# Two-field layers of a ranking tower: eight products per 2x2 block scheme, or seven

## The edit

The layers Wn1, Wn2 and Wa1 each take two operands (fields, or pairs) to a 2x2 block form: two operands by two halves of k, against weights of two halves of k by two halves of m. Seven products of quadrants (4 m tiles, 4 k tiles, 512 samples: 48 matmuls) are formed in place of eight, over sums and differences of blocks. For Wa1 each product is taken once for each half of the 2048 inputs. Sums of weight quadrants are made by accumulating DMAs from GpSimd's queue onto the piece in SBUF, for Q5 of the first layer by VectorE. Sums of operand blocks, and the sums of products that don't stay in a PSUM bank, are made by VectorE. Q5 of the first layer (BY_HALVES) runs over two halves of the samples, 256 columns each. Fields are gathered half a field at a time, turned by four VectorE transposes of 128x1024 each, and kept unsplit; the split of the next product's operand happens while one product runs. Wa2 and Wo2 run over the halves of their m tiles, the remaining rows are turned by TensorE transposes into free banks and added by VectorE. Weight pieces are now 2 m tiles by 4 k tiles, still 512 KB, in 7 raw slots. x0 is turned four k tiles at a time, the second four after the first quarter of P1.

```diff
-UNIT_WEIGHTS = [0, 0, 1, 1, 2, 3, 2, 3, 4, 5, 6, 7]
+P1, P2, Q5, Q6, Q7, P4, Q3 = range(7)
+STAGE_ENTRY = [0, 7, 14]
+BY_HALVES = 2
+STAGE_HALVES = [1, 1, 2]
+OZ, Z, TOP = 28, 32, 40            # entries: 28 quadrant products, Wo1, Wa2 and Wo2, top
+QUARTERS_OF = [4] * OZ + [8] * (Z - OZ) + [4] * (ENTRIES - Z)
+LOADED = {P1: (0, 0), P2: (1, 0), Q7: (0, 1), Q3: (1, 1)}
+ADDED = {Q5: (0, 1), Q6: (1, 1), Q7: (1, 1), P4: (1, 0)}
+TURNS_AT = {1: (1, 1, 7, 7), 2: (15, 16, 19, 23), 3: (24, 27, 28, 32), 4: (36, 40, 44, 47),
+            5: (55, 56, 59, 60), 6: (95, 99, 103, 107), 7: (111, 112, 117, 119)}
...
 # GpSimd
+            def add_quadrant(n, split):
...
+                    pool.wait_ge(w_lo, split + 1)
+                pool.dma_start(raw_piece(slot), quadrant_rows(8 * matrix_of(e) + 4 * mh + 2 * h, kh),
+                               accum_op=ALU.add).then_inc(w_sum[slot], 16)
...
 # ScalarE, at each quarter t of each entry e
+                    if t and t % 2 == 0:
+                        split_w(t // 2 + 1)
+                    for kk in range(2):
+                        if m == split_at[kk] and 2 <= e + 1 < ENTRIES:
+                            split_x(e + 1, kk)
...
+                    if t:
+                        evacuate(t - 1)
+                    if t > 2:
+                        activate_later(t - 3)
...
 # VectorE, at each quarter t of each entry e
+                    if t:
+                        evacuate(t - 1)
+                        combine(t - 1, (P2, Q3) if t < FIRST[3] else (Q3,))
+                    if t > 1:
+                        combine(t - 2, (Q7,) if t < FIRST[3] else (P2, Q7))
+                    if t and t % 2 == 0:
+                        split_w(t // 2 + 1)
+                    for kk in range(2):
+                        if m == split_at[kk] and 2 <= e + 1 < ENTRIES:
+                            split_x(e + 1, kk)
...
+                    for slot, at in TURNS_AT.items():
+                        for i in range(4):
+                            if at[i] == t:
+                                turn(slot, i)
+                    for at, key, i in SUMS:
+                        if at == t:
+                            operand_sum(*key, i)
...
+                V_.transpose(XR[:, SLOT_BUF[slot], :, b:b + 128].rearrange("p k (g b) -> p g k b", b=32),
+                             staging(slot, h)[:, 1024 * (i % 2):1024 * (i % 2 + 1)]
+                             .rearrange("p (g h k) -> p g k h", g=4, k=KT)).then_inc(turned, 1)
...
 # TensorE
+            keep_running(IDLE_PRODUCTS)                # 28 products of the identity
...
+            for e in range(OZ):
...
+                if e == BY_HALVES:
+                    for i in range(2):
+                        pe.wait_ge(x_lo, x_done(e, i))
+                        for m in range(4):
...
+                            mm = product(bank0 + m, t // 2 % 2, t % 2, x0, i == 0, True, None, half_batch(i))
...
+                    product(bank0 + m, t // 2 % 2, t % 2, x0, fresh, last_half(e), x_there if m == 0 else None)\
+                        .then_inc(quarter, 1)
...
-                    last = nc.tensor.matmul(PS[:, m, P * b:P * (b + 1)], tile[:, m, :],
-                                            ident[:, :].bitcast(FP32), start=False, stop=False)
+                    turn = nc.tensor.transpose(PS[:, bank_of(k % 4), P * b:P * (b + 1)], tile[:, k, :],
+                                               ident[:, :].bitcast(FP32))
```

More of the change, by code:

```diff
@@ new lines, with half_batch, stage_of, product_of @@
+FIRST = [sum(QUARTERS_OF[:e]) for e in range(ENTRIES + 1)]
+QUARTERS = FIRST[ENTRIES]
+PIECES = QUARTERS // 2 + 1
+DENSE_K = 8 * KT + TOP1_PIECES
+def half_batch(i):
+    return slice(256 * i, 256 * i + 256)
+def stage_of(e):
+    return 0 if e < 7 else 1 if e < 14 else 2
+def product_of(e):
+    s = stage_of(e)
+    return (e - STAGE_ENTRY[s]) // STAGE_HALVES[s]
+def half_of(e):
+    s = stage_of(e)
+    return (e - STAGE_ENTRY[s]) % STAGE_HALVES[s]
+def last_half(e):
+    return half_of(e) == STAGE_HALVES[stage_of(e)] - 1
@@ new lines, in entry_of, with matrix_of, raw_slot @@
+def entry_of(s, j, half=0):
+    return STAGE_ENTRY[s] + j * STAGE_HALVES[s] + half
+def matrix_of(e):
+    return stage_of(e) + half_of(e)
+LOADED = {P1: (0, 0), P2: (1, 0), Q7: (0, 1), Q3: (1, 1)}
+ADDED = {Q5: (0, 1), Q6: (1, 1), Q7: (1, 1), P4: (1, 0)}
+R_SLOT = 4
+R_PIECES = [2 * e + h for s in range(3) for j in (P2, Q7, Q3) for half in range(STAGE_HALVES[s])
+            for e in [entry_of(s, j, half)] for h in range(2)]
+def raw_slot(n):
+    if n >= 2 * OZ:
+        return (n - 2 * OZ) % 7
+    if n in R_PIECES:
+        return R_SLOT + R_PIECES.index(n) % 3
+    s, half = stage_of(n // 2), half_of(n // 2)
+    return 2 * (half if s == 2 else s) + n % 2
@@ new lines, with x_done @@
+RAW_LOADED, W_SUMMED = {}, {}
+_loads, _sums = [0, 0, 16, 16, 0, 0, 0], [0] * 7
+for _n in range(PIECES):
+    _j, _slot = product_of(_n // 2) if _n < 2 * OZ else None, raw_slot(_n)
+    if _j is None or _j in LOADED:
+        _loads[_slot] += 16
+    RAW_LOADED[_n] = _loads[_slot]
+    if _j in ADDED and _n // 2 != entry_of(0, Q5):
+        _sums[_slot] += 16
+        W_SUMMED[_n] = _sums[_slot]
+def x_done(e, kk):
+    return 4 * e + 2 * kk + 2 if e < 2 else 8 + 2 * (e - 2 - sum(e >= i for i in KEPT_X)) + kk + 1
@@ L144, in dlrm_tower @@
+        raw_in = [sem(f"raw_in{r}") for r in range(7)]
+        w_sum = [sem(f"w_sum{r}") for r in range(7)]
         w_hi, w_lo = sem("w_hi"), sem("w_lo")
[L145 to L150, removed]
+        x_hi, x_lo = sem("x_hi"), sem("x_lo")
@@ new lines, in operand_place, with out_place @@
+        def operand_place(s, j, half):
+            if s == 2:
+                return {Q5: (2 + half, 4), Q6: (4 + half, 0), Q7: (6 + half, 0), Q3: (4 + half, 4)}[j]
+            one, two, s1 = ((0, 1, (2, 4)) if s == 0 else (3, 2, (1, 4)))
+            return {P1: (one, 0), P2: (one, 4), Q5: s1, Q6: (one, 0), Q7: (two, 0), P4: (two, 4), Q3: (one, 4)}[j]
+        def out_place(s, which):
+            one, two = ((2, 3), (1, 0), (2, 3))[s]
+            return {"C11": (one, 0), "C12": (one, 4), "C21": (two, 0), "C22": (two, 4)}[which]
@@ L184, in _, with load @@
[L184 to L191, removed]
+            def load(n):
+                slot = raw_slot(n)
+                sp.dma_start(raw_piece(slot), quadrant_rows(*block_rows(n))).then_inc(raw_in[slot], 16)
@@ new lines, in load_after @@
+            def load_after(n, split):
+                sp.wait_ge(w_lo, split + 1)
+                load(n)
+            load(0)
+            load(1)
+            for b in range(BT):
+                sp.wait_ge(x0_in[b], 16)
+            load(2)
+            load(3)
+            for h in range(2):
+                sp.dma_start(raw_piece(2 + h), quadrant_rows(4 + 2 * h, 0)).then_inc(raw_in[2 + h], 16)
+            load(8)
+            for h in range(2):
+                sp.wait_ge(t1_sum, h + 1)
+                load(14 + h)
@@ L193, in _ @@
+            last = PIECES - 1
+            sp.wait_ge(w_lo, last - 6)
+            sp.dma_start(WR[:, raw_slot(last), :],
+                         weights[DENSE_K:DENSE_K + 1, :, :].rearrange("o p c -> p (o c)"))\
+                .then_inc(raw_in[raw_slot(last)], 16)
             sp.wait_ge(y_ready, 1)
@@ new lines, in add_piece @@
+            def add_piece(s, j, h, half=0):
+                e = entry_of(s, j, half)
+                before = None if j == Q7 else entry_of(s, {Q5: P1, Q6: Q5, P4: Q6}[j], half)
+                add_quadrant(2 * e + h, None if before is None else 2 * before + h)
+            pool.wait_ge(rows1_ready, 1)
+            for h in range(2):
+                gather_half(1, h)
+            pool.wait_ge(setup_done, 1)
+            gather_half(2, 0, range(4))
+            for j in (Q6, Q7):
+                for h in range(2):
+                    add_piece(0, j, h)
@@ new lines, in _ @@
+            gather_half(2, 0, range(4, 8))
+            for h in range(2):
+                add_piece(0, P4, h)
+            gather_half(2, 1)
+            for h in range(2):
+                gather_half(3, h)
+            gather_half(4, 0)
+            for j in (Q5, Q6, Q7):
+                for h in range(2):
+                    add_piece(1, j, h)
+            gather_half(4, 1)
+            for h in range(2):
+                add_piece(1, P4, h)
+            pool.wait_ge(sums, sum_done(1, S4, 0, 1))
@@ new lines, in _ @@
+            pool.wait_ge(x_lo, x_done(entry_of(1, Q7), 1))
+            for h in range(2):
+                gather_half(5, h)
+            for half in range(2):
+                for h in range(2):
+                    add_piece(2, Q5, h, half)
+            pool.wait_ge(turned, turned_count(5, 1))
+            gather_half(6, 0)
+            for j in (Q6, Q7, P4):
+                for half in range(2):
+                    for h in range(2):
+                        add_piece(2, j, h, half)
```

(151 more changed lines are left out.)

675 lines of the change are left out of this document (424 added, 251 removed), and 3 rows, old and new, of the table slot.

## The program it belongs to

```python
e = stack([tbl_f[ids[:, f]] for f in range(8)], axis=1)            # 512 x 8 x 1024
t  = tanh(relu(e[:, not_idx] @ Wn1 + bn1) @ Wn2 + bn2)             # two fields
iv = e with the fields not_idx replaced by t
def pair_fuse(pairs, W1, b1, W2, b2):                              # W1 is 2048 x 1024
    v = concatenate([iv[:, pairs[:, 0]], iv[:, pairs[:, 1]]], -1)
    return relu(v @ W1 + b1) @ W2 + b2
and_out = pair_fuse([[0, 1], [2, 3]], Wa1, ba1, Wa2, ba2)          # two pairs
or_out  = pair_fuse([[4, 5]], Wo1, bo1, Wo2, bo2)                  # one pair
z = (and_out.sum(1) + or_out.sum(1) + sum of the remaining fields of iv) / count
h = relu(concatenate([z, dense_ctx]) @ W_top1 + b_top1)            # 1040 x 512
h = relu(h @ W_top2 + b_top2)
y = h @ W_top3
```

## Baseline

| what | before |
|---|---|
| device time, median of 3 | 597.98 us (597.95 to 599.14) |
| span of the profiled execution (first to last instruction) | 594.9 us |
| mean granted TensorE clock in it | 0.994 |
| PE busy | 578.7 us (97%), 2532 matmul records |
| PEld (weight loads, beside PE) | 477.7 us (80%) |
| DVE busy | 292.8 us (49%) |
| ACT busy | 222.6 us (37%) |
| POOL busy | 164.7 us (28%) |
| DMA | 87.07 MB, mean 146 GB/s |

### One profiled run, no edit

How to read it: one execution, slowest core, us unless ns; L and a number is a source line. 1 busy time by engine, 2 the same in 40 slices (tenths; PEclk the granted TensorE clock), 3 DMA queues, 4 the chain that set the end, 5 groups by cost and what they waited for, 6 DMA issues and landing times.

```text
span 594.9 us, 8039 instructions
## 1 busy us (share of the span) xinstructions
PE 578.7 (97%) x2532; PEld 477.7 (80%) x2533; DVE 292.8 (49%) x465; ACT 222.6 (37%) x337; POOL 164.7 (28%) x152
## 2 busy tenths in 40 slices
PE   3999999999999999999999999999999997999998
PEld 3788888888888888888888888888888887988685
DVE  6866567666332765666223998652333121033321
ACT  2655555655344323332221444233343211044333
POOL 3433233333000533243001333466545440000000
PEclk9999999999999999999999999999999998999899
DMA  6544444444333544444233343569999996023300
GB/s 225 171 126 147 159 134 140 152 158 126 106 104 107 168 146 129 141 150 128 94 106 123 107 158 119 191 203 254 255 256 254 255 260 176 1 71 107 110 37 0
DMA packets 25767, 87.07 MB, mean 146 GB/s; under 512 B 4337, under 2 KB 4593, under 8 KB 25746
## 3 DMA queue, kind: packets, MB, share of 16 engines
q1 hardware_dynamic: 14754, 53.11, 27.0%
q0 software_dynamic: 10560, 33.56, 22.4%
q10 hardware_dynamic: 432, 0.11, 0.1%
HBM read 86.77 MB, written 0.00 MB: 146 GB/s over the span
## 4 chain that ended last, share of the span: by engine, by line
PE 78%; DMA 17%; DVE 2%; issue 1%; POOL 1%; ACT 0%; ACTq 0%; DVEq 0%; POOLq 0%
PE PS L485 74%; DMA V<-table,rows_rest 16%; PE PS L547 3%; PE PS L576 1%; POOL V L220 1%; DMA gathered<-identity 1%; PE PS L563 1%; DVE W L409 0%; PE PS L583 0%; POOL gathered L209 0%; DVE turned L347 0%; DVE gathered L351 0%; DVE X L404 0%; ACT V L298 0%; DVE turned L398 0%
## 5 line engine op out<-in xcount | busy, mean ns | idle before, releaser
L485 PE MATMUL PS<-X,W 128*128 (+1 forms) x2400 | 546.7, 390 | 1.3 <-DVE X L428 1.2
L485 PEld LDWEIGHTS PS<-X,W 128*128 128x128 f32 x2400 | 451.4, 188 | 96.4 <-DVE W L409 1.4
L209 POOL DMA_INDIRECT gathered<-table,rows x112 | 108.6, 970 | 275.6 <-DVE turned L398 253.8
L409 DVE TENSOR_TENSOR W<-w_raw,W 128x1024 fp32r<-128x1024 f32 x101 | 122.1, 1209 | 98.6 <-ACT W L237 89.0
L237 ACT ACTIVATE W<-w_raw 128x1024 fp32r<-128x1024 f32 x101 | 106.7, 1056 | 164.1 <-PE PS L485 131.9
L414 DVE TENSOR_TENSOR X<-PS,X (+1 forms) x52 | 36.0, 692 | 168.0 <-ACT X L250 168.0
L398 DVE STREAM_TRANSPOSE turned<-gathered 128x256 f32<-128x256 f32 x112 | 68.2, 647 | 1.2
L248 ACT ACTIVATE PS<-PS,col (+1 forms) x44 | 29.1, 662 | 105.1 <-PE PS L485 90.3
L220 POOL DMA_INDIRECT V<-table,rows_rest x32 | 51.8, 1618 | 42.2 <-DMA V<-table,rows_rest 40.7
L241 ACT ACTIVATE X<-turned 128x256 f32 (+1 forms) x112 | 45.1, 414 | 34.9 <-DVE turned L398 29.4
L404 DVE TENSOR_TENSOR X<-turned,X 128x256 f32 (+1 forms) x112 | 42.4, 420 | 0.1
(11 more groups left out here) (53 smaller groups left out, 45.7 us busy)
## 6 DMA issues: line engine op xcount, KB each, us to landing
w_raw<-weights SPq DMA_DIRECT2D x101, 512.0 KB
gathered<-table,rows POOLq DMA_INDIRECT x112
V<-table,rows_rest POOLq DMA_INDIRECT x32
gathered<-ints SPq DMA_DIRECT2D x1, 84.0 KB, 2.1
gathered<-identity ACTq DMA_DIRECT2D x1, 64.0 KB
V<-table,rows POOLq DMA_INDIRECT x4, 5.6
V<-dense_t SPq DMA_DIRECT2D x1, 32.0 KB, 3.3
V<-w_dense SPq DMA_DIRECT2D x1, 32.0 KB, 3.3
```

The lines of the kernel that those rows point to most:

```text
L209: pool.indirect_dma_start(gathered[:, c % STAGE, :], None, table_quarters, bass.IndirectOffsetOnAxis(ap=rows[:, c // GROUPS, c % GROUPS:c ...
L409: V_.tensor_tensor(W_f[:, slot, 1, :], w_raw[:, slot, :], W_f[:, slot, 0, :].bitcast(FP32), ALU.subtract).then_inc(w_lo, 1)
L485: last = nc.tensor.matmul(PS[:, bank, :], w_of(slot, ws, k), x(xs, k), start=start and k == 0 and n == 0, stop=stop and k == k_tiles - 1 a ...
```

## Expected

The prediction took TensorE to bound the kernel almost everywhere: 598 - 43.7 - 9.7 + 7 + 10, about 561.5 us, brought to 560 us by small dense-part gains. It expected 548 to 583 us, with chance 0.92 of faster.

## On the chip

The edit saved 8.3% of the run time.

The changed kernel took 547.86 us (median of 4 runs, 545.71 to 550.86) against 597.97 us (median of the three runs above and one more), a ratio of 0.917 (95% interval 0.9134 to 0.9206). The profiled spans are 547.1 and 594.9 us, 47.8 us apart.

A forecast was written before the change was run, and what follows sets the result against it.

The forecast's parts named there:

- 192 matmuls less: Wn1 and Wn2 lose 48 matmuls each, Wa1 96; at 0.2278 us each, 43.7 us less on TensorE.
- remaining rows by transposes: 64 identity records of 15.5 us give way to transposes, priced by 32 at the start (5.8 us): 9.7 us less.
- dense part: Small gains in the dense part, bringing the sum from about 561.5 us to 560 us.
- Q5 of the first layer in halves: 96 matmuls of 256 columns, if paced by a 188 ns weight load, take 18.0 us against 10.9: 7 us more.
- waits between the products: 5 us of stalls in nearly full two-field layers, 5 us at the start where turns precede P2's weight splits.
- VectorE's nearly full order: In a two-field layer of about 76.5 us, VectorE has some 72 us of work in a fixed order.
- The weight sums fit into a product's time: Accumulating four 512 KB transfers took 12.32 us, so one weight sum should fit within a product's 10.9 us.
- The strongest way to the other side: Weight sums and VectorE's fixed order make TensorE wait 2.3 us in each of 28 quadrant products: 64 us, about 609 us.

## Afterwards

### Why the prediction was right in its direction and too cautious in size

The main cause of the 50 us is what was forecast: TensorE bounds the kernel, and seven products instead of eight leave out 192 matmuls. With an eighth product put back they cost 43.5 us (the span against that of a run that likewise had no long wait, less the 1.3 us by which their waits differ); the forecast was 43.7. The terms around it, in us of the profiled spans:

| term | forecast | measured | from |
|---|---|---|---|
| 192 matmuls less | -43.7 | -43.5 | one product put back |
| remaining rows by transposes | -9.7 | -11.7 | 15.5 us busy to 3.8; put back alone |
| dense part | -1.5 | -4.4 | put back alone |
| Q5 of the first layer in halves | +7 | +1.3 | 12.2 us busy where 48 full matmuls take 10.9 |
| waits between the products | +10 | +6.9 | 10.0 us, less the 3.1 us that the kernel before waited for rows |
| slow clock after a wait | none | +1.5 | clock 0.50 and 0.77 for 2 us each |
| second half of x0 turned inside the first product, which starts 0.45 us earlier | none | +1.3 | 1.7 - 0.45 |
| sum | -38 | -48.6 | spans: -47.8 |

Four sizes were wrong, and the first did most. P2 and Q5 below are the second and the third of the seven products.

- The halves of Q5 (its 512 samples taken in two passes of 256 columns) were priced at 7 us by taking the weight load's record, 188 ns, for the pace of a matmul of 256 columns. Measured: 48 of them in 6.01 us, 0.125 us each. 48 loads of 188 ns would be 9.0 us, so they overlap, and a pace can't be read from the record. The Trainium skill, "TensorE: Matmul & The Clock Gate", section "LDWEIGHTS (loading the stationary operand)", gives the columns divided by 1.2 in ns, for 128 columns an estimate of 107 ns; the measured pace of 125 ns is in keeping with that, while no run here shows how long a load alone holds up the next one. In one pass of 512 columns the product makes TensorE wait 7.9 us for the second half of the samples, and the kernel takes 552.9 us; against a profile with the same second layer and no long wait there, that costs about 8 us.
- The dense part (16 more input rows of the top layer, now four fp32r products of 96 rows among the others) was worth 4.4 us, not 1.5: with four fp32 products in a row put back, eight fp32 records of 16 rows took 3.7 us, and in the 4 us behind them the granted clock was 0.58, with TensorE busy all along. In the kernel before it was 0.61 at the same place.
- The turns of the remaining rows were taken from x0's turns (5.8 us for 32, which had to wait for rows); back to back 32 take 3.8 us.
- The waits were forecast at 10 us and came to 10.0, 4.8 at the start and 5.2 in the second layer, but the 3.1 us that the kernel before waits for its last rows were not taken off. That the second layer's 5 us came out is luck: their mechanism was another, and some runs don't have them.

VectorE's nearly full order was named as the risk, and at the start it is the cause: when the turns there were put behind P2's weight split, P2's wait of 2.2 us moved into Q5 and the time stayed (548.6 us); with 2.4 us of VectorE's work handed to the DMAs, and one operand sum moved later, Q5's wait fell by half, from 3.2 to 1.7 us.

In the second layer the mechanism was another. The weight sums fit into a product's time, as forecast (8.1 us in the median from issue to landing, against 10.9), but one of them was issued late, because a gather on GpSimd ahead of it took 9.56 us instead of 0.95. It was held up while VectorE ran operations with two SBUF inputs back to back for 9 us, and went on when VectorE began a transpose; in nine profiles ten gathers of a field's rows took 4 us or more, and each ended 0.9 to 1.0 us after a break in such a stretch (a transpose, or a moment in which VectorE was idle). Eight small transposes, one ahead of each operand sum of that layer, took the time to 542.3 us, though they add work; all six runs were faster than any of the changed kernel's four. Another order of GpSimd's issues gave 542.0 us as well, but lost it (546.9 us) when VectorE's start was shifted too. With breaks, that order and a shifted start together it was 540.6 us. The Trainium skill, "SBUF — State Buffer", section "Who interferes with whom", says that a VectorE instruction with two SBUF inputs contends with a GpSimd instruction that reads SBUF, and that one with at most one such input does not, outside the modes that use both ports. The trace agrees: the gather just ahead, beside a transpose, took 0.95 us. It shows besides that a gather can lose its turn at seven boundaries between VectorE's operations. Not every run has it. The profile of the kernel with the rows added by the identity, whose second layer is the same, has no gather over 2 us ahead of that weight sum: in the same stretch of VectorE's two took 1.62 and 1.97 us. What decides at a boundary is open.

The profiles of this second layer tell the cost apart. Of seven, three have a gather of 9.6 us ahead of Q5's weight sum, and these three have a wait of 3.9 to 4.0 us there; the other four have neither. The second wait, 1.23 us, goes with a later gather of 5.05 us in the same way: four profiles have both (the wait is 1.2 to 1.3 us), one has the gather and 0.6 us of wait, and two have neither. That the run times of the changed kernel spread over 5 us for this reason is argued, not shown; with GpSimd's order changed they spread over 2 us, with the breaks over 3.6. The clock points the same way: with the rows added by the identity, two runs with a mean granted clock of 1.000 took 553.0 and 554.6 us, and two with 0.994 took 560.0 and 560.4.

The strongest way to the other side, 2.3 us of waiting in each of the 28 quadrant products, did not happen: from 163 us to the top layers, which includes all 14 products of the third layer, TensorE did not wait once. The 609 us given for it leave out the 7 us of Q5's halves that stand in the main sum; with them, and the small gains, it would have been about 614.

### What to carry to other kernels

Where TensorE is busy nearly without a break, count its matmuls at their measured pace: that term came out within 0.2 us of the runs, while prices taken from the length of single records (a weight load, a transpose that had to wait) were off by up to 5.7 us. When a wait is removed at one place, look at the next wait on the same engine's order before adding up the gain; here P2's wait only moved to Q5. Before a difference of two kernels is put down to the change, look whether a chance hold-up stands in only one of the two profiles; here that was worth over 5 us. GpSimd's DMAs that others wait for should not stand behind others during a long run of two-input VectorE operations, or that run should have breaks.

### What the runs showed of the hardware that was not expected

- GpSimd gathers that usually take 0.95 us took 9.56, 8.79 and 5.05 us in stretches of two-input VectorE operations on SBUF; one that waited there went on at a VectorE transpose of 0.23 us and took 3.23.
- After 4 us without work the granted clock was 0.50 for 2 us, after 8 us of waiting 0.50 for over 3 us. After a wait of 3.16 us it was 0.50 for 4 us in one run, and after one of 3.19 us it stayed at 1.00 in another. It also fell to 0.58 with TensorE fully busy, behind 3.7 us of fp32 products of 16 rows.
- At the very start the clock column says 1.00 while 12 products took 5.39 us instead of 2.99, unless products of the identity ran ahead of them; there the pace has to be read from the records, and what slows it is not shown.
